# Preparing the second half's gate and gram products during the first half's tail, and moving its other pieces one tile forward

## The chip, the cores and the metric

One core of one Trainium2 chip runs the kernel. The metric is the device time of one execution in microseconds; less is better. A core has a TensorE (PE, matrix products, with its weight loads shown as PEld), a VectorE (DVE), a ScalarE (ACT), a GpSimd (POOL) and a SyncE (SP, which here issues DMAs). Each runs its own list of instructions in order, and they wait for each other on semaphores.

## The reference, cut to what matters

The input is `x`, 64 blocks of 32 tokens with 128 channels, all in fp32. One layer is computed:

```
x = x + attn(cond(x))        # cond: attention with an image slot; attn: gated delta rule, 4 heads
x = x + ffn(cond2(x))        # cond2: banded attention, 16 heads of 64; ffn: 8 experts, top 2

attn(h):
  q, k, v = silu(short_conv(h @ Wq)), silu(short_conv(h @ Wk)), silu(short_conv(h @ Wv))
  beta = sigmoid(h @ Wb);  q, k = l2norm(q), l2norm(k)
  A = -(k*beta @ k.T) * strictly_lower;  A = (I - A)^-1  by forward substitution   # the gram and "invert"
  u = A @ v;  delta = keep(q @ k.T) @ u                                            # "solved", "read_out"
  fs, fl = fir_conv(v, 7 taps), fir_conv(v, 31 taps)                               # "short", "long"
  gate = gelu(h @ W1 + b1) @ W2 + b2                                               # "gates", "sums"
  w = softmax(gate + alpha * mean(mean, std, max of each branch))
  o = w0*fs + w1*fl + w2*delta + w3*v                                              # "mixed"
  o = o * rsqrt(mean(o*o) + 1e-5) * norm_w;  return o @ Wo                         # "finish", "normalise", "out_proj"
```

## The kernel before, in words

The 2048 tokens are 16 tiles of 128. Stage 1 (`tile1`) makes `cond` for all of them. Stage 2 is `attn`, made for two halves of 1024 tokens. Stage 3 (`tile3`, 16 tiles) is `cond2` and the router's products, and the experts come last. Stage 2's first half runs among stage 1's tiles and, from about 170 to 225 us, alone. This last stretch is called the tail of the first half here. Stage 2's second half is cut into pieces, which are put between the steps of stage 3's tiles 0 to 7 (TH is 8). Then comes the second half's own tail, and tiles 8 to 15.

No scheduler orders the work: each engine's program is written out by hand. What a tile takes along stands in tables: `SECOND` for TensorE (L780) and for ScalarE (L1092, with `MIDDLE` and `LATER` at L1094), and `FILL`, `INSIDE`, `AFTER` and `END` for VectorE (L1426 to L1432). A key of a table is a tile of stage 3. Behind tile 7 stand `weight_sums`, `mixed`, `squares`, `normalise` and `residual` on VectorE (L1435 to L1438), `finish` on ScalarE (L1098) and `out_proj(1)` on TensorE (L785).

A tile of stage 3 goes as follows.

- TensorE (L743): products for the queries and the first half of the keys (`proj3`, L683), the turning of the image weights of the tile before (`image3`), the second half of the keys, then `weigh3` (L698) of the tile before, `keys3`, `scores3` (L719), `output3` of the tile before, the pieces, and `turn3`. `weigh3(t)` waits for GpSimd's `diag3(t)`, for ScalarE's copy of the image weights and for `logits3(t - 1)` of VectorE.
- ScalarE (L1025): evicts the query products (`project3s`), runs the `middle` pieces, evicts the first half of the keys, the image weights, the second half of the keys, runs the `later` pieces, then `weighed3`, `keys3s`, `softexp3`, `out3`, the pieces, and `rows3`.
- VectorE (L1371): `keys3` (L1326) lays out the keys, then `fill` pieces, `mask3` and the maximum, `pieces`, `norm3` (L1351, which ends with the transpose at L1365), `last` pieces, `logits3` (L1367) of the tile before, and `end` pieces.
- GpSimd: `diag3` of the tile before (L409) and `shift3` (L400).

In PSUM, stage 3 uses banks 0 to 5. Banks 6 and 7 go round among the pieces, in the order of the list `USES`; `take` waits until the use before in the same bank is free. The second half's convolution inputs stand in banks 0 to 5 (k in 0 and 1, q in 2 and 3, v in 4 and 5) until VectorE's `convolve` (L1181) has used them; the semaphore `b_hc` counts that. `gelus` (L936) and `silus` (L926) are ScalarE's; each change of function set costs it an ACT_TABLE_LOAD. `gram` (L638), `readings`, `short`, `long`, `solved` and `read_out` are `diagonal` products (L628): 128 small 32x32 products, each with two records in the trace.

The join of stages 2 and 3, on TensorE:

```
solved(0)
read_out(0)
out_proj(0)
pe.wait_ge(s_z2, 16)
pe.wait_ge(b_hc, 6)
SECOND = {0: (lambda h: gates(h, 0, 1, 2, 3), gram), 1: (sums,), 2: (readings, short), 3: (long,), 4: (solved,), 5: (read_out,)}
for t in range(TH):
    tile3(t, SECOND.get(t, ()))
```

## Time and profile before

| | us |
|---|---|
| median of 3 runs | 627.18 |
| lowest and highest run | 626.81 and 630.37 |
| the profiled execution's own time | 628.77 |
| its span in the profile | 625.9 |
| TensorE, VectorE, ScalarE, GpSimd busy | 424.9, 411.7, 270.9, 134.7 |

The span runs from the first to the last instruction of the profiled execution, and its own time has 2.9 us around it. All places below are microseconds from the start of the span. Busy time counts instructions in an engine, not waits, and fp32 products show as two records each. A row of the timeline gives the start, the busy time of the merged instructions, the engine, the line, the operation and, in brackets, how long the engine had been idle before and who ended that.

### The profile page before, as it was taken

The numbers are of one execution on the slowest core, as the hardware profiler recorded it, in microseconds if no ns is written. First come the engines' busy times: TensorE is split into PE (matmuls) and PEld (weight loads), VectorE is DVE, ScalarE is ACT, GpSimd is POOL, SyncE is SP. The second block draws the span as 40 slices with busy tenths as digits, with TensorE's granted clock in tenths as the row PEclk, the third lists the DMA queues.
The fourth block names the chain that finished last, engine by engine and source line by source line (L and its number), as shares of the span: only waits on it lengthen the run. The fifth ranks groups of instructions, "written<-read, shape, count | busy, mean of one in ns | idle before, by whom it ended". The sixth has DMA issues, their size and how long they took to land.

```text
span 625.9 us, 18738 instructions
## 1 busy us (share of the span) xinstructions
PE 424.9 (68%) x8196; PEld 328.0 (52%) x8196; DVE 411.7 (66%) x962; ACT 270.9 (43%) x646; POOL 134.7 (22%) x136
## 2 busy tenths in 40 slices
PE   5988786887770075985876865478788875239950
PEld 2765454545540052765766864267677765227730
DVE  0667688589999942578588887837746661614535
ACT  4345437543252345761543655176536542003410
POOL 3311101100100002012012211103222555632560
PEclk9889888796575568887886898599969996559985
DMA  9973000000000000000000000070000000111216
GB/s 293 249 176 70 2 2 1 3 3 5 3 3 1 0 1 2 2 2 6 2 3 2 4 3 1 1 269 3 2 1 3 28 18 27 43 55 41 57 36 201
DMA packets 26536, 25.39 MB, mean 41 GB/s; under 512 B 3920, under 2 KB 22576, under 8 KB 26264
## 3 DMA queue, kind: packets, MB, share of 16 engines
q1 hardware_dynamic: 24664, 20.83, 12.2%
q0 software_dynamic: 1792, 3.38, 1.7%
q8 instruction: 64, 1.05, 0.7%
q14 instruction: 16, 0.13, 0.1%
HBM read 14.61 MB, written 9.59 MB: 39 GB/s over the span
## 4 chain that ended last, share of the span: by engine, by line
PE 35%; DVE 33%; issue 13%; ACT 8%; POOL 7%; DMA 3%; SPq 0%; POOLq 0%; DVEq 0%; ACTq 0%
PE PS L688 5%; POOL xscr L423 4%; DVE AR L1181 3%; PE PS L734 3%; DVE AR L1240 3%; PE PS L827 3%; DVE AR L1238 2%; ACT AR L993 2%; PE PS L543 2%; PE PS L635 2%; PE PS L834 2%; PE PS L726 2%; DVE AR L1295 2%; PE PS L716 1%; DVE AR L1338 1%
## 5 line engine op out<-in xcount | busy, mean ns | idle before, releaser
L688 PE MATMUL PS<-XT,W 128*128 128x128 f32 x512 | 79.3, 316 | 10.7 <-ACT AR L993 7.2
L993 ACT ACTIVATE AR<-PS,W 128x128 f32<-128x128 f32 x256 | 71.5, 374 | 33.4 <-PE PS L688 33.0
L688 PEld LDWEIGHTS PS<-XT,W 128*128 128x128 f32 x512 | 73.5, 226 | 16.8 <-ACT AR L993 10.4
L400 POOL TENSOR_TENSOR AR<-AR,SM 128x544 f32<-128x544 f32 x16 | 18.9, 1183 | 214.6 <-DVE SM L1349 214.6
L409 POOL TENSOR_TENSOR AR<-AR,Cn 128x512 f32<-128x512 f32 x32 | 32.9, 1048 | 69.7 <-DVE AR L1365 69.7
L1338 DVE COPY AR<-AR 64x512 f32<-64x512 f32 x64 | 27.2, 426 | 27.7 <-ACT AR L993 26.9
L380 POOL TENSOR_TENSOR AR<-AR,SM 128x528 f32<-128x528 f32 x16 | 17.1, 1072 | 112.9 <-DVE SM L1137 112.9
L635 PE MATMUL PS<-AR 32*32 32x32 f32 x2048 | 24.3, 205 | 24.3 <-issue 24.3
L635 PEld LDWEIGHTS PS<-AR 32*32 32x32 f32 x2048 | 22.0, 116 | 29.5 <-issue 29.3
L734 PE MATMUL PS<-AR,W 128*128 128x128 f32 x256 | 37.3, 306 | 0.0
L1110 ACT ACTIVATE AR<-PS,W 128x308 f32<-128x308 f32 x32 | 16.6, 518 | 47.9 <-PE PS L827 47.9
L734 PEld LDWEIGHTS PS<-AR,W 128*128 128x128 f32 x256 | 34.2, 215 | 2.2 <-issue 0.7
L423 POOL DMA_INDIRECT xscr<-AR,SM x32 | 31.4, 981 | 15.0 <-issue 8.3
L709 PE MATMUL PS<-AR 64*64 64x64 f32 x1024 | 22.8, 241 | 16.9 <-DVE SM L1369 7.3
L1181 DVE SCALAR_TENSOR_TENSOR AR<-PS,W,AR 128x496 f32<-128x496 f32 (+2 forms) x36 | 25.5, 714 | 8.7 <-ACT AR L924 7.8
L680 PE MATMUL PS<-AR,W 128*128 128x512 f32 x8 | 7.6, 1101 | 34.6 <-DVE AR L1317 34.6
L709 PEld LDWEIGHTS PS<-AR 64*64 64x64 f32 x1024 | 20.1, 152 | 20.6 <-issue 18.5
L462 POOL DMA_INDIRECT yscr<-AR,SM x24 | 22.8, 951 | 31.9 <-DVE AR L1553 26.2
L726 PE MATMUL PS<-AR 128*32 128x68 f32 x1024 | 20.2, 228 | 8.8 <-DVE AR L1338 7.9
L1369 DVE TENSOR_TENSOR SM<-PS,W 128x8 f32<-128x8 f32 x16 | 2.6, 163 | 34.8 <-ACT AR L1023 34.8
L1015 ACT ACTIVATE AR<-PS 128x512 f32<-128x512 f32 x32 | 17.4, 598 | 17.3 <-PE PS L709 17.2
L1240 DVE TENSOR_TENSOR AR<-AR 128x30 f32<-128x30 f32 (+14 forms) x60 | 23.1, 385 | 2.1
(237 smaller groups left out, 990.9 us busy)
## 6 DMA issues: line engine op xcount, KB each, us to landing
AR<-fc SPq DMA_DIRECT2D x2, 2048.0 KB, 11.3
W<-w SPq DMA_DIRECT2D x1, 3702.5 KB, 14.7
xscr<-AR SPq DMA_DIRECT2D x1, 2451.0 KB, 21.6
yscr<-AR SPq DMA_DIRECT2D x8, 256.0 KB, 4.5
AR<-yscr SPq DMA_DIRECT2D x8, 256.0 KB, 4.6
AR<-xscr SPq DMA_DIRECT2D x16, 64.5 KB
XT<-xT SPq DMA_DIRECT2D x4, 256.0 KB, 9.0
out<-AR SPq DMA_DIRECT2D x4, 256.0 KB, 2.3
```

The source lines that it names most:

```text
L409: pool.tensor_tensor(PTd[:, h], PTc.rearrange("p (h o q) -> p h o q", h=H3, o=1)[:, h].broadcast_to([P, H3 // 2, 2, L]), cs("jm2").rearran ...
L423: pool.indirect_dma_start(out=xscr, out_offset=bass.IndirectOffsetOnAxis(ap=sI[:, s * T + t:s * T + t + 1], axis=0), in_=Y[:, t, :], in_of ...
L462: pool.indirect_dma_start(out=yscr, out_offset=bass.IndirectOffsetOnAxis(ap=gI[0:b - a, 3 * e + s:3 * e + s + 1], axis=0), in_=YO[0:b - a, ...
L635: ins = mm(PS[o, b, 32 * i:32 * i + 32], lhs[o, 16 * c + i, :], rhs[o, 16 * c + i, :], start=True, stop=True)
L688: ins = mm(PS[:, c // 4, (c % 4) * P:(c % 4 + 1) * P], wt(name, c * P, (c + 1) * P), x, start=True, stop=True)
L709: ins = mm(PS[o:o + 64, 4 + f, (h // 2) * 64:(h // 2 + 1) * 64], kt3[64 * f:64 * f + 64, 64 * h:64 * h + 64], PTd[64 * f:64 * f + 64, h].r ...
L726: ins = mm(PS[32 * j:32 * j + 32, 2 + c // 4, (c % 4) * 68:(c % 4 + 1) * 68], qs[:, c, 32 * j:32 * j + 32], kx3[:, c, j].rearrange("p h k ...
L734: ins = mm(bank(4, P), wt("wo3", c * P, (c + 1) * P), aT3[:, c, :], start=False, stop=(c == C3 - 1))
L993: ins = A(dst[:, c, :], PS[:, c // 4, (c % 4) * P:(c % 4 + 1) * P], ACT.Identity, bias=wt(bias, c, c + 1))
L1181: ins = dve.scalar_tensor_tensor(out=y[:, :, s:L], in0=x[:, :, 0:L - s], scalar=wt("cw" + name, 3 - s, 4 - s), in1=y[:, :, s:L], op0=ALU.m ...
L1240: link(dve.tensor_tensor(X[:, j + 1:L, 0:j], X[:, j + 1:L, 0:j], u, ALU.add))
L1338: ins = dve.tensor_copy(kx3[o, c, :, f, 1:L + 1], kpl[o, c].rearrange("p c (j n) -> p c j n", j=J))
```

## The change

Six things change.

1. TensorE makes `gates(1)` and `gram(1)` between `read_out(0)` and `out_proj(0)`, no longer in tile 0. ScalarE's `gelus(1)` and the first four `silus(1)` are put between the steps of `finish(0)`, which is split into `finish_square` and `finish_roots`. VectorE's `gram_turned(1)` comes just ahead of tile 0.
2. The gelu results of the second half get a place of their own (`g1T[1]`).
3. `out_proj(0)` writes banks 2 and 3 and no longer has a turn in banks 6 and 7. It waits for `b_hc` 4, and two new semaphores, `b_op` and `b_res`, tie it to `residual(0)`.
4. Tile 0 starts on the first half of the residual (`b_res` 1). The wait for the last convolution (`b_hc` 6) moves into tile 1, and `scores3(0)` waits for `b_res` 2.
5. `sums` goes to tile 0, and every other piece of the second half one tile forward, on all three engines.
6. `weight_sums` and `mixed(1, 1)` go into tile 6, `squares` and `normalise` into tile 7, with ScalarE's two `finish_square(1)` in the middle of tile 7 and `finish_roots(1)` behind its softmax. `out_proj(1)` and `residual(1)` stay behind tile 7.

```diff
@@ -156,7 +156,7 @@
         tmp = br(14336, 256)
-        g1T = br(12288, 2 * NH).rearrange("p (m n) -> p m n", m=2)
+        g1T = [x.rearrange("p (m n) -> p m n", m=2) for x in (br(12288, 2 * NH), br(0, 2 * NH))]
         sqq = S[0]
@@ -234,8 +234,8 @@
         (b_tap, b_hp, b_hc, b_silu, b_sq, b_vt, b_vtc, b_inv, b_st, b_bn, b_vb, b_tm, b_dev, b_dd, b_ddsq,
-         b_dsq, b_lm, b_std, b_stds, b_ee, b_exp, b_mix, b_osq, b_oms, b_ors, b_on) = (sem(f"b_{n}") for n in (
-             "tap hp hc silu sq vt vtc inv st bn vb tm dev dd ddsq dsq lm std stds ee exp mix osq oms ors on").split())
+         b_dsq, b_lm, b_std, b_stds, b_ee, b_exp, b_mix, b_osq, b_oms, b_ors, b_on, b_op, b_res) = (sem(f"b_{n}") for n in (
+             "tap hp hc silu sq vt vtc inv st bn vb tm dev dd ddsq dsq lm std stds ee exp mix osq oms ors on op res").split())
         (c_q, c_qs, c_k, c_ks, c_kx, c_t, c_ts, c_s, c_s1, c_mx, c_s3, c_p, c_pn, c_ptc, c_pie, c_ptd, c_pit, c_pits, c_pv, c_at,
@@ -254,7 +254,9 @@
             USES += [(half, "g1", n) for n in range(4)]
-            USES += [(half, n, c) for n in ("gn", "st", "at", "fs", "fl", "u", "o", "op") for c in range(2)]
+            USES += [(half, n, c) for n in ("gn", "st", "at", "fs", "fl", "u", "o") for c in range(2)]
+            if half:
+                USES += [(half, "op", c) for c in range(2)]
         JOINED = ("st", "gn")
@@ -649,7 +651,7 @@
                     for m in range(2):
-                        mm(bank(b), wt("gw2E", m * P, (m + 1) * P), g1T[:, m, cols], start=False, stop=False)
+                        mm(bank(b), wt("gw2E", m * P, (m + 1) * P), g1T[half][:, m, cols], start=False, stop=False)
                     filled(mm(bank(b), cs("hmE"), sqq[:, cols], start=False, stop=True), half, "st", c)
@@ -674,10 +676,14 @@
             def out_proj(half):
+                if half == 0:
+                    pe.wait_ge(b_hc, 4)
                 for c in range(2):
                     pe.wait_ge(b_on, 2 * half + c + 1)
-                    b = take(half, "op", c)
-                    filled(mm(bank(b), wt("opT"), OT[:, c * NC:(c + 1) * NC], start=True, stop=True), half, "op", c)
+                    if half:
+                        filled(mm(bank(take(half, "op", c)), wt("opT"), OT[:, c * NC:(c + 1) * NC], start=True, stop=True), half, "op", c)
+                    else:
+                        mm(bank(2 + c), wt("opT"), OT[:, c * NC:(c + 1) * NC], start=True, stop=True).then_inc(b_op, 1)

@@ -742,12 +748,16 @@
                 if t < T:
-                    if t % (T // CH) == 0:
-                        await_freed(pe, t // TH, "op", t // 4 % 2)
+                    if t % (T // CH) == 0 and t < TH:
+                        pe.wait_ge(b_res, t // 4 + 1)
+                    elif t % (T // CH) == 0:
+                        await_freed(pe, 1, "op", t // 4 % 2)
                     if t >= 1:
...
                     proj3(t, "wk3", c_k, range(C3 // 2))
+                if t == 1:
+                    pe.wait_ge(b_hc, 6)
                 if t >= 1 and t != TH:
@@ -756,6 +766,8 @@
                     keys3(t)
+                    if t == 0:
+                        pe.wait_ge(b_res, 2)
                     scores3(t)
@@ -774,10 +786,11 @@
             read_out(0)
+            gates(1, 0, 1, 2, 3)
+            gram(1)
             out_proj(0)
             pe.wait_ge(s_z2, 16)
-            pe.wait_ge(b_hc, 6)
-            SECOND = {0: (lambda h: gates(h, 0, 1, 2, 3), gram), 1: (sums,), 2: (readings, short), 3: (long,), 4: (solved,), 5: (read_out,)}
+            SECOND = {0: (sums,), 1: (readings, short), 2: (long,), 3: (solved,), 4: (read_out,)}
             for t in range(TH):
@@ -937,7 +950,7 @@
                     b = await_full(act, half, "g1", n)
-                    freed(A(g1T[:, m, c * NC:(c + 1) * NC], bank(b), ACT.Gelu, bias=wt("gb1", m, m + 1)), half, "g1", n)
+                    freed(A(g1T[half][:, m, c * NC:(c + 1) * NC], bank(b), ACT.Gelu, bias=wt("gb1", m, m + 1)), half, "g1", n)

@@ -977,10 +990,11 @@

-            def finish(half):
-                for g in range(2):
-                    act.wait_ge(b_mix, 2 * half + g + 1)
-                    A(chunk(OS, g), chunk(O, g), ACT.Square).then_inc(b_osq, 1)
+            def finish_square(half, g):
+                act.wait_ge(b_mix, 2 * half + g + 1)
+                A(chunk(OS, g), chunk(O, g), ACT.Square).then_inc(b_osq, 1)
+
+            def finish_roots(half):
                 for g in range(2):
@@ -1086,16 +1100,20 @@
             taps(1, *HEAD[1])
-            for rest in (solved, variances, delta_square, delta_root, gate_exp, finish):
+            for rest in (solved, variances, delta_square, delta_root, gate_exp):
                 rest(0)
-            silus(1, *HEAD[1][:4])
-            SECOND = {0: (gelus, lambda h: silus(h, *HEAD[1][4:])), 1: (by_channel, norms), 2: (lambda h: filtered(h, 0, "fs"),), 3: (lambda h: filtered(h, 1, "fl"),), 4: (solved,),
-                      5: (variances,), 6: (delta_square,)}
-            MIDDLE, LATER = {7: (delta_root,)}, {7: (gate_exp,)}
+            gelus(1)
+            finish_square(0, 0)
+            silus(1, *HEAD[1][:2])
+            finish_square(0, 1)
+            finish_roots(0)
+            silus(1, *HEAD[1][2:4])
+            SECOND = {0: (lambda h: silus(h, *HEAD[1][4:]), norms), 1: (by_channel, lambda h: filtered(h, 0, "fs")), 2: (lambda h: filtered(h, 1, "fl"),), 3: (solved,),
+                      4: (variances,), 5: (delta_square,), 7: (finish_roots,)}
+            MIDDLE, LATER = {6: (delta_root,), 7: (lambda h: finish_square(h, 0), lambda h: finish_square(h, 1))}, {6: (gate_exp,)}
             for t in range(TH):
...
             image3s(TH - 1)
-            finish(1)
             for t in range(TH, T + 1):
@@ -1318,9 +1336,17 @@
                 for c in range(2):
-                    b = await_full(dve, half, "op", c)
                     n = 2 * half + c
-                    freed(dve.tensor_tensor(XT[:, n * NC:(n + 1) * NC], XT[:, n * NC:(n + 1) * NC], bank(b), ALU.add), half, "op", c)
+                    if half:
+                        b = await_full(dve, half, "op", c)
+                    else:
+                        dve.wait_ge(b_op, c + 1)
+                        b = 2 + c
+                    ins = dve.tensor_tensor(XT[:, n * NC:(n + 1) * NC], XT[:, n * NC:(n + 1) * NC], bank(b), ALU.add)
+                    if half:
+                        freed(ins, half, "op", c)
+                    else:
+                        ins.then_inc(b_res, 1)

@@ -1423,19 +1449,17 @@
             convolve(1, ("v", 1))
-            FILL = {2: (lambda h: invert(h, 1, 4),), 3: (lambda h: invert(h, 14, 16),), 4: (lambda h: invert(h, 24, 27),)}
-            INSIDE = {2: (lambda h: invert(h, 4, 8),), 3: (lambda h: invert(h, 16, 19),), 4: (lambda h: invert(h, 27, 31), inverse_turned),
-                      5: (deviations,), 6: (delta_peak,), 7: (lambda h: mixed(h, 0),)}
-            AFTER = {0: (gram_turned, v_turned), 1: (lambda h: stats(h, 2), sums_turned), 2: (readings_out, lambda h: invert(h, 8, 14)),
-                     3: (scaled, lambda h: invert(h, 19, 24)), 4: (lambda h: stats(h, 0, "fs"), lambda h: stats(h, 1, "fl")), 5: (spreads, delta_means),
-                     6: (delta_spread,)}
-            END = {1: (scale_system, mask_system), 6: (logits,)}
+            gram_turned(1)
+            FILL = {1: (lambda h: invert(h, 1, 4),), 2: (lambda h: invert(h, 14, 16),), 3: (lambda h: invert(h, 24, 27),)}
+            INSIDE = {1: (lambda h: invert(h, 4, 8),), 2: (lambda h: invert(h, 16, 19),), 3: (lambda h: invert(h, 27, 31), inverse_turned),
+                      4: (deviations,), 5: (delta_peak,), 6: (lambda h: mixed(h, 0),), 7: (squares,)}
+            AFTER = {0: (sums_turned, v_turned, lambda h: stats(h, 2)), 1: (readings_out, lambda h: invert(h, 8, 14)),
+                     2: (scaled, lambda h: invert(h, 19, 24)), 3: (lambda h: stats(h, 0, "fs"), lambda h: stats(h, 1, "fl")), 4: (spreads, delta_means),
+                     5: (delta_spread,), 6: (weight_sums, lambda h: mixed(h, 1)), 7: (normalise,)}
+            END = {0: (scale_system, mask_system), 5: (logits,)}
             for t in range(TH):
                 tile3(t, INSIDE.get(t, ()), FILL.get(t, ()), AFTER.get(t, ()), END.get(t, ()))
-            weight_sums(1)
-            mixed(1, 1)
-            for rest in (squares, normalise, residual):
-                rest(1)
+            residual(1)
```

## Rows read from the trace of the kernel before

**Rows 1.** The chain that ended last, page, part 4: shares of the span by engine.

```profile
PE 35%; DVE 33%; issue 13%; ACT 8%; POOL 7%; DMA 3%; SPq 0%; POOLq 0%; DVEq 0%; ACTq 0%
```

**Rows 2.** Windows: stretch, length, busy us (instructions) of each engine, TensorE clock, DMA.

```profile
191.00:218.00 27.00, 0.10 (x1) 0.10 (x1) 25.53 (x43) 8.88 (x12) 0.00 (x0) 0.50 0.00 0
...
262.00:269.00 7.00, 7.00 (x20) 3.18 (x19) 5.09 (x10) 4.09 (x4) 2.34 (x3) 1.00 0.00 0
...
393.00:402.00 9.00, 1.78 (x65) 1.59 (x57) 8.18 (x15) 2.23 (x4) 0.55 (x1) 0.50 0.00 0
```

**Rows 3.** Timeline, 202 to 225 us: start, busy us, engine, line, operation, idle before.

```profile
202.24 0.31 ACT L978 ACTIVATE SM<-SM 128x128 f32<-128x128 f32 x1 [1.83 <-DVE SM L1290]
...
208.84 0.63 ACT L983 ACTIVATE AR<-AR 128x512 f32<-128x512 f32 x1 [6.28 <-DVE AR L1299]
...
216.21 1.28 ACT L931 ACT_TABLE_LOAD   x1
...
217.50 1.67 ACT L931 ACTIVATE AR<-AR 128x512 f32<-128x512 f32 x3
...
217.90 3.78 PE L680 MATMUL PS<-AR,W 128*128 128x512 f32 x4 [27.37 <-DVE AR L1317]
...
221.47 1.27 DVE L1323 TENSOR_TENSOR XT<-XT,PS 128x512 f32<-128x512 f32 x2
...
224.99 6.22 PE L688 MATMUL PS<-XT,W 128*128 128x128 f32 x32 [3.30 <-DVE AR L1181]
```

**Rows 4.** Timeline, tile 0: scores, last gate products, the turning of the gram.

```profile
233.60 1.16 PE L726 MATMUL PS<-AR 128*32 128x68 f32 x64
...
240.29 3.66 PE L626 MATMUL PS<-hT,W 128*128 128x512 f32 x4 [3.62 <-ACT AR L940]
...
250.37 1.25 DVE L1196 STREAM_TRANSPOSE AR<-PS 128x1024 f32<-128x1024 f32 x1 [9.40 <-PE PS L635]
```

**Rows 5.** Timeline, tile 1 up to the scores of tile 2.

```profile
265.65 1.18 DVE L1253 TENSOR_REDUCE SM<-AR 128x32 f32<-128x1024 f32 x1
...
268.92 1.25 DVE L1202 STREAM_TRANSPOSE AR<-PS 128x1024 f32<-128x1024 f32 x1 [0.75 <-PE PS L653]
...
272.84 0.21 DVE L1210 STREAM_TRANSPOSE SM<-SM 128x32 f32<-128x32 f32 x1
...
279.59 1.15 PE L726 MATMUL PS<-AR 128*32 128x68 f32 x64
```

**Rows 6.** Timeline, the 32x32 products of `read_out(0)` (`diagonal`): first and last piece.

```profile
183.26 1.81 PE L635 MATMUL PS<-AR 32*32 32x32 f32 x116 [0.73 <-issue]
...
190.11 0.42 PE L635 MATMUL PS<-AR 32*32 32x32 f32 x12 [1.52 <-issue]
```

**Rows 7.** Timeline, tile 6: scores, and the last step of its softmax.

```profile
367.08 1.16 PE L726 MATMUL PS<-AR 128*32 128x68 f32 x64
...
373.81 0.70 DVE L1365 STREAM_TRANSPOSE AR<-AR 128x512 f32<-128x512 f32 x1
```

**Rows 8.** Timeline, tile 7 and the tail behind it, up to tile 8.

```profile
378.37 1.12 ACT L993 ACTIVATE AR<-PS,W 128x128 f32<-128x128 f32 x4
...
380.69 1.15 PE L726 MATMUL PS<-AR 128*32 128x68 f32 x64
...
383.37 3.39 DVE L1295 TENSOR_TENSOR AR<-AR,SM 128x512 f32<-128x512 f32 x4
...
391.79 0.80 DVE L1304 SCALAR_TENSOR_TENSOR SM<-SM 128x32 f32<-128x32 f32 x1
...
392.69 2.04 PE L709 MATMUL PS<-AR 64*64 64x64 f32 x64 [1.41 <-POOL AR L409]
...
397.26 0.69 DVE L1299 TENSOR_TENSOR AR<-AR 128x512 f32<-128x512 f32 x1
...
401.96 3.78 PE L680 MATMUL PS<-AR,W 128*128 128x512 f32 x4 [7.22 <-DVE AR L1317]
...
405.53 2.91 PE L688 MATMUL PS<-XT,W 128*128 128x128 f32 x16
```

## The prediction

> **What bounds the kernel now.** I read the page's chain first: TensorE has 35% of it and VectorE 33% [rows 1], so no engine is the bound throughout and each stage must be read alone. The windows come next. From 191 to 218 us TensorE is busy 0.10 of 27 us while VectorE is busy 25.53; from 393 to 402 us it is busy 1.78 of 9 and VectorE 8.18. In both its granted clock is 0.50, the lower level of 1.2 GHz; in 262 to 269, seven busy microseconds, it is 1.00, or 2.4 GHz [rows 2]. So there are two stretches, one in each half's tail, in which VectorE alone sets the pace. The timeline then shows what ends each. The first ends with `out_proj(0)` at 217.90 after 27.37 idle, the residual at 221.47, and tile 0's first product at 224.99, released by the last convolution [rows 3]. Tile 0 has its scores at 233.60; behind them stand the gate products, where TensorE waits for ScalarE's gelus, and the gram, whose turning by VectorE starts only at 250.37 after 9.40 idle [rows 4]. That long tile is the target, and there TensorE is late, not VectorE. The second tail runs from tile 7's scores at 380.69 to tile 8's first product at 405.53 [rows 8].
>
> All places below are in the profiled execution, whose own time is 628.77 us. I forecast a difference from it and take that from the median, 627.18, which lies 1.6 lower.
>
> **The first tail.** `gate_exp(0)` ends at 202.55 [rows 3]. A table load of 1.28 brings ScalarE to 203.8. The gate products 0 and 1 can be made while TensorE idles. Products 2 and 3 wait for the first gelus and take 3.66 together at the low clock [rows 4], so the last gelu is through at about 209.0. `finish_square(0, 0)` waited until 208.84 before and takes 0.63: 209.6. Another load of 1.28 and two silus of 0.56 (1.67 for three) follow [rows 3]: 212.0. The gram takes as long as `read_out(0)`, 183.26 to 190.53, or 7.3 [rows 6], and ends at 219.3. The second `finish_square` and the roots come no later, as their input from VectorE is unchanged. So the gram costs `out_proj(0)` 1.4 (219.3 for 217.90), and its 3.78 then ends at 223.1. The first residual is still ready by then and tile 0 starts at 223.3, for 224.99. TensorE has then worked almost without a pause since 212 at the cost of short issue gaps, so I expect the clock to be up sooner than in the 6.22 us of the first 32 records [rows 3], and count 1.1 for it. The scores of tile 0 come at 230.9, that is 2.7 earlier. Bounds: 1.0 earlier if a stall in the gram is longer, 4.3 if out_proj isn't delayed and the clock is at its upper level from the start. VectorE's `gram_turned(1)` (1.25 and a reciprocal) and the last convolution lie ahead of the key layout, which waits for ScalarE's evictions anyway; without that cover they would cost 1.6. The DMAs are not touched, but the two 2 MB loads of SP's queue, behind `out_proj(1)`'s release, start as much earlier as tile 8.
>
> A rule speaks against this place, as the change adds switches of ScalarE's function set ahead of the gram. The row shows a load of 1.28 at 216.21 and the first silu at 217.50, right behind it [rows 3]. The Trainium skill (ScalarE: Activation LUTs, What ACT_TABLE_LOAD costs) has each switch at 2.66 us, as a drain follows the load. This trace shows no such drain. By the rule the gram would start 2.8 later, which is a rival below.
>
> **Tile 0 and the shift.** TensorE is free at 232.0. `sums` takes 7.0, as its 16 records of 512 columns fill the window 262 to 269 [rows 2]: 239.0. VectorE's softmax is 7.4 behind the scores (367.08 to 374.51) [rows 7], at 238.3, so `sums` ends last. Its turning takes 1.6, then `v_turned` (a transpose as wide as L1202's 1.25) and `stats` (two reductions of 1.18 and a scaling) [rows 5]: 244.4. Before, VectorE waited here for ScalarE's `norms` until 272.84, 3.9 behind the start of the turning [rows 5]; now the reductions hide this. From `scale_system` to the next scores is 6.75 (272.84 to 279.59) [rows 5]. The scores of tile 1 come at 251.1, I take 251.0, and they stand where those of tile 2 did at 279.59: **28.6 earlier**. Bounds 26.0 and 30.2, by the start of tile 0 and one microsecond of order within it.
>
> Tiles 1 to 5 now carry what tiles 2 to 6 did, with `by_channel` (2 us of ScalarE) one place later, beside the readings, whose products take twice that. I count nothing. If that cover is gone it costs 2. So tile 6's scores come at 380.69 - 28.6 = 352.1.
>
> **Tile 6, which has grown.** Before, `mixed(1, 0)`, the softmax, `weight_sums` and `mixed(1, 1)` followed tile 7's scores and ended at 397.95, 17.3 behind them [rows 8]. Now they follow tile 6's, in the same order. What is new is what queues behind. ScalarE's `finish_square(1, 1)` waits for them in the middle of tile 7, and behind it on that queue stand four evictions (1.12), the image weights (0.3) and four more evictions. TensorE's `weigh3(6)` waits for those image weights and for `logits3(5)`, which now come after `mixed(1, 1)`. So it starts 17.3 + 0.63 + 1.12 + 0.3 = 19.3 behind the scores and takes 2.04 at the low clock, as at 392.69 [rows 8]. `keys3` adds 1.5 (8 records at the 0.19 each of rows 3's 6.22 for 32). Scores of tile 7: 352.1 + 22.9 = 375.0. Below, VectorE alone would bind: 17.3 + 2.3 for the key layout = 19.6. Above, 26, with the second evictions exposed and VectorE's operations held up as the 0.80 of L1304 is.
>
> **Tile 7, and what is left of the tail.** `squares` fits before the exponential is back. The softmax ends 7.4 behind the scores [rows 7]. `normalise` is twice a reciprocal of 0.25, a multiplication of 0.69 (as L1299) and a transpose of 0.71: 3.3. It now runs beside GpSimd's `diag3`. Four multiplications beside GpSimd took 3.39, where four at 0.69 are 2.76 [rows 8], so I add 0.6 to each round: 11.9. `logits3(6)` makes it 12.1. `weigh3(7)` waits for that and takes 2.04 again, as TensorE was idle: 14.1. From the first `out_proj(1)` to tile 8's first product is 3.6 (401.96 to 405.53) [rows 8]: **17.7** for 24.8 before. Bounds 15.0 (no contention, full clock) and 20.
>
> For the contention the Trainium skill (SBUF — State Buffer, Who interferes with whom) has the operation that issues second wait for the other's whole instruction. That would be up to 2.0 in place of my 1.2, and the sum 0.8 higher.
>
> **Sum.** -28.6 + 22.9 + (17.7 - 24.8) = **-12.8**. Time: 627.2 - 12.8 = **614.4 us**. Tile 8 starts at 392.7. Behind it nothing changes and I count no gain or loss. With all low bounds it is -20.4, with all high ones -5.9.
>
> **Rivals.**
> A. *More than that.* The clock stays at its upper level through tiles 6 and 7, so `weigh3` takes about 1 instead of 2 in both and `keys3` 1, and the image weights hide behind VectorE. For: tiles 0 to 5 keep TensorE busy. Against: 0.50 in the second tail [rows 2]. -18: 609.
> B. *The tail's work moves but isn't hidden.* VectorE is the bound in both tails [rows 2], and none of its operations is removed. If tile 6 costs 26.5 and tile 7 with the tail 21.5, -28.6 + 26.5 - 3.3 = -5.4: 621.8, within 1%.
> C. *The switch drains,* by the rule above. The gram ends at 222.1, the output product at 225.9, tile 0 starts 2.8 later, with the clock gain lost: -8.9, 618.3.
> D. *It doesn't do what it says.* The gram isn't ready until ScalarE's roots and the third silu are through (218), and the idle stretch stays empty. Then the gram ends at 225.5 and `out_proj(0)` at 229.3; tile 0 starts 4.5 later than before: -28.6 + 7.2 and the rest as forecast gives -5.6: 621.6.
> E. *Slower: TensorE falls to its lower clock in tiles 8 to 15.* The place is the restart at tile 8, which now follows two tiles with long pauses. The 2 levels show twice the time for the same columns (3.78 for four records of 512 columns [rows 8], 7.0 for sixteen [rows 2]). The chain has 35% of 625.9, 219 us, in TensorE. From 12.8 us of it changing level the gain is gone, and from 19 it is slower by 1%; with 22 it is 636. Against: tile 8's products are the same and followed a 0.50 stretch before too.
>
> **Chances.** Forecast 0.62 (its own range 610 to 618), A 0.17, B 0.09, C 0.05, D 0.03, E 0.04. The measurement tells about 1%, 6.3 us, from no change. Faster by over 1% (below 620.9) are the forecast, A and C: 0.84, and a third of B: 0.87. Within 1%: 0.09. Slower: 0.04. The range is 608 to 621: it leaves out the best corner of A, most of B and D, and E.
>
> **What would show it.** Right: `gram` rows between 212 and 220 and no gelus in tile 0; tile 0's scores near 231, tile 1's near 251, a constant 28.6 up to tile 6's at 352; a pause of TensorE before `weigh3(6)` ended by ScalarE or VectorE; tile 7's scores near 375, tile 8's first product near 393. Wrong: a drain behind the loads before the gram; tile 7's scores before 371 or behind 379; a TensorE clock below before's in tiles 8 to 15. The forecast falls if tile 0 is held by something other than `sums`, or if tile 6 takes over 26.

## The result and the profile after

The changed kernel takes 607.41 us, the median of four runs (604.33 to 611.38), and the kernel before 626.99 in its four. The ratio is 0.9686 with a 95% interval of 0.9636 to 0.9735: 19.6 us or 3.1% faster. The forecast was 614.4, or 12.8 faster, with a range of 608 to 621. So the direction and the place were right and the size was not; the time lies 0.6 below the range. The profiled execution took 606.37, its span is 604.2.

The page's chain after, for [rows 1]:

```profile
DVE 35%; PE 33%; issue 13%; POOL 7%; ACT 7%; DMA 3%; SPq 1%; POOLq 0%; DVEq 0%; ACTq 0%
```

The windows of the first tail, for [rows 2] (stretch, length, busy us of PE, PEld, DVE, ACT and POOL, clock, DMA):

```profile
199.00:214.00 15.00, 7.29 (x260) 4.82 (x260) 14.00 (x26) 10.39 (x15) 0.00 (x0) 0.61 0.01 2
214.00:219.00 5.00, 3.81 (x16) 1.15 (x6) 4.83 (x10) 2.81 (x5) 0.00 (x0) 0.57 0.00 0
219.00:224.00 5.00, 4.21 (x32) 3.80 (x32) 4.47 (x9) 3.35 (x13) 0.00 (x0) 1.00 0.02 3
```

TensorE is busy 7.3 of the 15 us from 199 on, where it had 0.10 of 27 before. From 219 on its clock is at 1.00. The timeline of the same stretch, up to tile 0's scores, for [rows 3]:

```profile
201.52 3.52 PE L628 MATMUL PS<-hT,W 128*128 128x512 f32 x4 [8.11 <-ACT AR L953]
...
206.39 1.28 ACT L944 ACT_TABLE_LOAD   x1
207.69 1.15 ACT L944 ACTIVATE AR<-AR 128x512 f32<-128x512 f32 x2
...
208.89 3.41 PE L637 MATMUL PS<-AR 32*32 32x32 f32 x236 [3.85 <-ACT AR L944]
...
213.64 0.53 PE L637 MATMUL PS<-AR 32*32 32x32 f32 x20 [1.34 <-issue]
...
214.90 3.64 PE L686 MATMUL PS<-AR,W 128*128 128x512 f32 x4 [0.73 <-DVE AR L1335]
...
218.39 1.27 DVE L1345 TENSOR_TENSOR XT<-XT,PS 128x512 f32<-128x512 f32 x2
...
219.21 2.02 PE L694 MATMUL PS<-XT,W 128*128 128x128 f32 x16 [0.67 <-DVE XT L1345]
...
226.08 1.15 PE L732 MATMUL PS<-AR 128*32 128x68 f32 x64
```

`gate_exp(0)` ends at 199.46 here. The set for the silus is loaded at 206.39 and the silus follow at 207.69, with no drain between. The gram starts 9.4 behind `gate_exp(0)`, as forecast, and runs from 208.89 to 214.17, that is 5.3 us and not 7.3: its first 236 records ran in one piece. `out_proj(0)` starts when VectorE has its input, so the gram costs it nothing. Tile 0's first product follows the first residual at once, and in this execution at the upper clock. Its scores come 26.6 behind the end of `gate_exp(0)`, where it was 31.05 before (202.55 to 233.60).

Tile 0 and the scores of tile 1, for [rows 5]:

```profile
234.41 1.25 DVE L1220 STREAM_TRANSPOSE AR<-PS 128x1024 f32<-128x1024 f32 x1 [0.96 <-PE PS L655]
...
239.84 0.21 DVE L1228 STREAM_TRANSPOSE SM<-SM 128x32 f32<-128x32 f32 x1
...
245.19 1.48 PE L732 MATMUL PS<-AR 128*32 128x68 f32 x64
```

`sums` ends at 234.3 and its turning begins, tile 1's scores follow 10.8 later. Tile 0 takes 19.1, where the forecast had 20.1. Up to `scale_system` it went as forecast (13.8 behind the scores for 13.5). From there to the next scores it is 5.4 (239.84 to 245.19), where the row of before had 6.75: there VectorE's key layout still waited 0.52 for ScalarE's evictions, here it does not. Tiles 6 and 7, for [rows 7, 8]:

```profile
346.99 1.15 PE L732 MATMUL PS<-AR 128*32 128x68 f32 x64
...
363.56 0.69 DVE L1317 TENSOR_TENSOR AR<-AR 128x512 f32<-128x512 f32 x1
...
364.29 0.63 ACT L995 ACTIVATE AR<-AR 128x512 f32<-128x512 f32 x1 [7.79 <-DVE AR L1317]
...
366.19 1.98 PE L715 MATMUL PS<-AR 64*64 64x64 f32 x64 [7.83 <-ACT AR L1019]
...
370.00 2.04 PE L732 MATMUL PS<-AR 128*32 128x68 f32 x64
...
378.45 1.50 DVE L1334 TENSOR_TENSOR AR<-AR,SM 128x512 f32<-128x512 f32 x1
...
382.22 0.13 DVE L1395 TENSOR_TENSOR SM<-PS,W 128x8 f32<-128x8 f32 x1
...
382.61 1.98 PE L715 MATMUL PS<-AR 64*64 64x64 f32 x64 [4.60 <-DVE SM L1395]
...
384.52 2.48 PE L684 MATMUL PS<-AR,W 128*128 128x512 f32 x4
...
386.92 2.05 PE L694 MATMUL PS<-XT,W 128*128 128x128 f32 x16
```

`mixed(1, 1)` ends 17.3 behind tile 6's scores (346.99 to 364.25), `finish_square(1, 1)` follows on ScalarE, and `weigh3(6)` starts after 7.83 idle, 19.2 behind the scores (forecast 19.3), at the low clock. Tile 6 takes 23.0 (forecast 22.9). In tile 7 one multiplication of `normalise` takes 1.50 beside GpSimd, `weigh3(7)` waits for `logits3(6)` and starts 12.6 behind the scores (forecast 12.1). Tile 8's first product still comes 16.9 behind them (forecast 17.7), as the clock rises during the output product: 2.48 where it was 3.78.

From scores to scores, in us, by the start of `scores3` in the timelines (the last column is tile 7's scores to tile 8's):

| profile | tile 0 | 1 | 2 | 3 | 4 | 5 | 6 | 7 |
|---|---|---|---|---|---|---|---|---|
| before | 24.8 | 21.2 | 26.2 | 20.3 | 21.5 | 19.5 | 13.6 | 32.5 |
| before_again | 25.0 | 21.5 | 26.4 | 19.3 | 24.8 | 19.5 | 13.6 | 32.5 |
| changed | 19.1 | 25.6 | 19.1 | 22.0 | 20.6 | 14.5 | 23.0 | 23.8 |
| changed_again | 19.1 | 24.5 | 20.1 | 22.3 | 19.8 | 13.6 | 23.0 | 24.5 |

Tiles 1 to 5 of the changed kernel carry what tiles 2 to 6 did. The length that differs most between the two profiles of the same kernel stands in tile 4: 21.5 in the first and 24.8 in the second.

### The profile page after: what moved, and what is told of

Same layout as the page of the kernel before. It is cut to its first block, busy times and chain, and to the rows that moved or that the text cites. A ratio compares the mean times of both kernels' runs of the same rounds, so it can differ in the third digit from the quotient of the medians.

```text
span 604.2 us, 18739 instructions
## 1 busy us (share of the span) xinstructions
PE 422.9 (70%) x8196; PEld 324.8 (54%) x8196; DVE 413.2 (68%) x962; ACT 271.2 (45%) x646; POOL 135.0 (22%) x136
## 3 DMA queue, kind: packets, MB, share of 16 engines
q1 hardware_dynamic: 24664, 20.83, 12.6%
## 4 chain that ended last, share of the span: by engine, by line
DVE 35%; PE 33%; issue 13%; POOL 7%; ACT 7%; DMA 3%; SPq 1%; POOLq 0%; DVEq 0%; ACTq 0%
POOL xscr L425 4%; PE PS L694 3%; DVE AR L1258 3%; PE PS L740 3%; DVE AR L1199 3%; PE PS L840 3%; DVE AR L1256 3%; ACT AR L1007 2%; PE PS L545 2%; PE PS L732 2%; PE PS L847 2%; DVE AR L1313 2%; PE PS L637 2%; DVE AR L1364 2%; PE PS L715 2%
## 5 line engine op out<-in xcount | busy, mean ns | idle before, releaser
L694 PE MATMUL PS<-XT,W 128*128 128x128 f32 x512 | 74.7, 302 | 9.3 <-ACT AR L1007 8.6
L694 PEld LDWEIGHTS PS<-XT,W 128*128 128x128 f32 x512 | 68.6, 212 | 15.9 <-ACT AR L1007 12.0
L637 PE MATMUL PS<-AR 32*32 32x32 f32 x2048 | 26.1, 213 | 26.3 <-issue 22.4
L637 PEld LDWEIGHTS PS<-AR 32*32 32x32 f32 x2048 | 23.9, 125 | 31.0 <-issue 25.6
L425 POOL DMA_INDIRECT xscr<-AR,SM x32 | 31.4, 980 | 14.9 <-issue 8.3
L1199 DVE SCALAR_TENSOR_TENSOR AR<-PS,W,AR 128x496 f32<-128x496 f32 (+2 forms) x36 | 25.5, 714 | 9.8 <-ACT AR L937 8.9
L464 POOL DMA_INDIRECT yscr<-AR,SM x24 | 22.8, 950 | 32.0 <-DVE AR L1577 26.2
L732 PE MATMUL PS<-AR 128*32 128x68 f32 x1024 | 22.0, 238 | 9.2 <-DVE AR L1364 7.9
L1372 DVE SCALAR_TENSOR_TENSOR AR<-PS,Cn 128x272 f32<-128x272 f32 x32 | 12.6, 435 | 19.9 <-PE PS L732 19.8
L732 PEld LDWEIGHTS PS<-AR 128*32 128x32 f32 x1024 | 18.1, 118 | 13.6 <-issue 11.7
L1029 ACT ACTIVATE AR<-PS 128x512 f32<-128x512 f32 x32 | 17.4, 598 | 14.4 <-PE PS L715 14.2
## 6 DMA issues: line engine op xcount, KB each, us to landing
W<-w SPq DMA_DIRECT2D x1, 3702.5 KB, 14.5
```

Source lines behind the costliest of these rows:

```text
L425: pool.indirect_dma_start(out=xscr, out_offset=bass.IndirectOffsetOnAxis(ap=sI[:, s * T + t:s * T + t + 1], axis=0), in_=Y[:, t, :], in_of ...
L464: pool.indirect_dma_start(out=yscr, out_offset=bass.IndirectOffsetOnAxis(ap=gI[0:b - a, 3 * e + s:3 * e + s + 1], axis=0), in_=YO[0:b - a, ...
L637: ins = mm(PS[o, b, 32 * i:32 * i + 32], lhs[o, 16 * c + i, :], rhs[o, 16 * c + i, :], start=True, stop=True)
L694: ins = mm(PS[:, c // 4, (c % 4) * P:(c % 4 + 1) * P], wt(name, c * P, (c + 1) * P), x, start=True, stop=True)
L732: ins = mm(PS[32 * j:32 * j + 32, 2 + c // 4, (c % 4) * 68:(c % 4 + 1) * 68], qs[:, c, 32 * j:32 * j + 32], kx3[:, c, j].rearrange("p h k ...
L1199: ins = dve.scalar_tensor_tensor(out=y[:, :, s:L], in0=x[:, :, 0:L - s], scalar=wt("cw" + name, 3 - s, 4 - s), in1=y[:, :, s:L], op0=ALU.m ...
```

## The experiments

All ratios are against the kernel before on the same chip. Where an interval is given, it is the 95% interval.

| run | median us (runs) | before | ratio |
|---|---|---|---|
| changed_again | 607.36 (6) | 629.77 | 0.9656 [0.9619, 0.9693] |
| changed_third | 607.66 (6) | 627.18 | 0.9668 [0.9622, 0.9715] |
| before_again | 629.97 (1) | 629.77 | |
| fill_only | 615.04 (4) | 629.77 | 0.9769 [0.9721, 0.9817] |
| old_tail | 608.44 (4) | 629.77 | 0.9631 [0.9574, 0.9688] |
| squares_behind | 607.55 (4) | 628.35 | 0.9615 [0.9533, 0.9697] |
| unblocked | 600.73 (6) | 630.23 | 0.9548 [0.9499, 0.9598] |
| unblocked_2 | 602.26 (6) | 627.18 | 0.9595 [0.9559, 0.9631] |
| late_start | 609.43 (4) | 630.23 | 0.9671 [0.9613, 0.9729] |
| gram_behind | 610.17 (5) | 630.23 | 0.9683 [0.9627, 0.9738] |
| before_warm | 625.67 (4) | 630.23 | unclear |
| before_warm_through | 624.53 (4) | 628.35 | 0.9889 [0.9812, 0.9966] |
| before_padded | 620.23 (4) | 628.35 | 0.9888 [0.9796, 0.9981] |
| before_padded_2 | 620.90 (6) | 627.18 | 0.9906 [0.9866, 0.9947] |
| changed_padded | 613.02 (4) | 628.35 | 0.9732 [0.9625, 0.9838] |
| changed_padded_2 | 612.48 (6) | 627.18 | 0.9768 [0.9730, 0.9805] |

Single executions of one kernel lie up to 11 us apart, so differences of 2 us between two medians of four runs decide nothing. There the profile does, by the length of one tile. It also shows where the executions differ. This table cuts each profile at the start of `gate_exp(0)` and at tile 8's first product. The change touches the middle column alone.

| profile | up to `gate_exp(0)` | from there to tile 8 | behind |
|---|---|---|---|
| before, before_again | 202.2, 201.4 | 203.3, 206.0 | 217.6, 217.6 |
| changed, changed_again, changed_third | 199.2, 198.7, 198.8 | 187.8, 188.5, 188.0 | 214.5, 213.4, 212.5 |
| fill_only | 203.9 | 190.4 | 215.2 |
| old_tail | 204.5 | 183.7 | 218.1 |
| unblocked, unblocked_2 | 198.3, 203.4 | 181.4, 179.9 | 212.6, 213.9 |
| before_padded, before_padded_2 | 201.3, 201.7 | 200.1, 199.7 | 212.7, 217.3 |
| changed_padded, changed_padded_2 | 198.7, 203.2 | 191.2, 192.0 | 213.0, 212.5 |

Two profiles of one kernel differ by up to 5.1 in the first column and 4.6 in the last, but by at most 1.5 in the middle one, or 2.7 for before.

**The same kernels again.**

> The changed kernel once more, as it is. In its first profile 16.3 us of the gain lie between the end of gate_exp(0) and the scores of tile 11, which the change touches, and about 5.5 lie in stretches with the same instructions: 3.1 before gate_exp(0) and 2.4 in tile 11, with different granted clocks. Theory 1 (those 5.5 are chance, from where the clock happens to fall in an execution): the gain over many rounds is 15 to 18, and in the new profile the place of gate_exp(0) and the length of tile 11 differ from the first profile's. Theory 2 (the change makes them): the gain stays at 19 to 22, gate_exp(0) ends near 199.5 and tile 11 to 12 is 13.8 again.

> The kernel before once more, with a profile. Theory 1 (chance): gate_exp(0) ends anywhere from 199 to 203 and the distance of the scores of tiles 11 and 12 anywhere from 13.8 to 16.3. Theory 2: 202.5 and 16.3 again.

The gain stays: 22.4 here, 19.5 in changed_third. So it is no chance, and the theory of 15 to 18 fell in its number. But `gate_exp(0)`, ahead of which nothing is changed, started at 198.7 and 201.4 here and at 203.9 and 204.5 in fill_only and old_tail, which share that code, and unblocked has 198.3 in one execution and 203.4 in the other. So the 3.1 us before it go with the execution and not with the change. In the middle column the change is worth 16.5 (means of 204.6 and 188.1). What the times show beyond that, 3 to 6 us, lies in stretches whose instructions it leaves as they are, and no run here says how much of it would stay over many executions. Tile 11 took 16.3 again in before and 14.8 in changed_again, 14.7 in before_warm, so it goes with neither kernel.

**Only the first tail filled.** The pieces of the tiles and the second tail are those of before.

```diff
-SECOND = {0: (sums,), 1: (readings, short), 2: (long,), 3: (solved,), 4: (read_out,)}
+SECOND = {1: (sums,), 2: (readings, short), 3: (long,), 4: (solved,), 5: (read_out,)}
...
-                     5: (delta_spread,), 6: (weight_sums, lambda h: mixed(h, 1)), 7: (normalise,)}
+AFTER = {0: (v_turned,), 1: (lambda h: stats(h, 2), sums_turned), 2: (readings_out, lambda h: invert(h, 8, 14)),
```

> Only the gates and the gram go into the first tail, with the earlier start of tile 0; all other pieces stay in their tiles and the second tail is as before. My theory: tile 0's scores come 4.4 earlier than before and tile 0 shrinks from 24.8 to 14.5, the length of a tile with little in it, and all else shifts: 14.7 faster, 612. Rival (it pays only with the shift, because tile 0 is then held by the silus and the turning of v): 8 faster or less.

It took 615.04, 14.7 below before, and tile 0 took 14.4. By the times that is two thirds of the whole gain, by the middle column more: 14.2 of 16.5. The rest comes with the shift of the pieces; the second tail, hidden as it is here, takes time instead (old_tail below).

**How tile 0 starts.** Four runs. late_start has the old wait back in front of tile 0, gram_behind has the gram behind the output product. The two others are the kernel before with products that nobody reads.

```diff
+pe.wait_ge(b_hc, 6)                       # late_start, behind out_proj(0)
...
-gram(1)                                   # gram_behind
 out_proj(0)
+gram(1)
...
+for c in range(2):                        # before_warm, ahead of out_proj(0)
+    await_freed(pe, 0, "o", c)
+pe.wait_ge(b_mix, 1)
+for n in range(6):
+    mm(bank(6 + n % 2), wt("gw1T", 0, P), hT[:, 2 * NC:3 * NC], start=True, stop=True)
...
+pe.wait_ge(b_hc, 2)                       # before_warm_through has these too, behind out_proj(0)
+for n in range(5):
+    mm(bank(n % 2), wt("gw1T", 0, P), hT[:, 2 * NC:3 * NC], start=True, stop=True)
```

> The changed kernel, but tile 0 waits for the last convolution (b_hc 6) again, as before. It undoes the earlier start alone. Theory 1 (clock and start each carry a part): tile 0's first product 2.6 later than in the changed kernel and its scores 2 to 2.6 later; gate_exp(0) to scores 29.2 for 26.9. The time is 2 to 2.6 higher. Theory 2 (the start is all): 31.2, and 4.4 higher.

> The changed kernel, but the gram comes behind out_proj(0), no longer ahead of it. TensorE then makes it between the output product and tile 0: by its 5.3 us there (7.3 at the low clock) tile 0's start moves from 219.2 to about 224 to 226, and the scores 5 to 6 later. Rival (the gram isn't on the path, since ScalarE and VectorE set tile 0): less than 2 later.

> The kernel before, plus six products of 512 columns that nobody reads, made by TensorE in the first tail from mixed(0, 0) on (about 205 to 215 us). Theory 1 (the filled tail gives back time of itself, because TensorE enters out_proj(0) and tile 0 at its upper clock): from the end of gate_exp(0) to tile 0's scores 1.5 to 2 less than the 31.2 of before, and the time 1.5 to 2 lower. Theory 2 (the earlier start of tile 0 makes the whole of the 4.4): the distance stays at 31.2, or grows by what the products delay out_proj(0).

> The kernel before with the six unread products of before_warm, and five more between out_proj(0) and tile 0, so that TensorE has no pause there. In before_warm the clock was up for out_proj(0), but 4.35 us of waiting followed and tile 0's 32 records took 6.72 at the low clock. Theory 1 (the clock counts only if it is up when tile 0 starts): tile 0's first product at its place of before, 22.7 behind the start of gate_exp(0), or up to 0.5 later, its first 16 records in 2.0 without a break, and the scores 29.7 behind gate_exp(0)'s end where before has 31.1: 1.4 to 1.6 earlier. Theory 2 (tile 0 is held by ScalarE's evictions at either clock): 31.1.

The timeline of late_start around tile 0's start, and windows of its output product and of the 5 us at tile 0's start in changed_again:

```profile
219.03 3.75 PE L686 MATMUL PS<-AR,W 128*128 128x512 f32 x4 [0.47 <-DVE AR L1336]
...
226.02 6.59 PE L694 MATMUL PS<-XT,W 128*128 128x128 f32 x32 [3.24 <-DVE AR L1200]
...
234.87 1.16 PE L732 MATMUL PS<-AR 128*32 128x68 f32 x64
...
219.00:223.00 4.00, 3.75 (x4) 1.12 (x4) 3.86 (x7) 1.95 (x4) 0.00 (x0) 0.50 0.00 0
...
219.00:224.00 5.00, 5.00 (x26) 5.00 (x27) 4.04 (x8) 2.29 (x8) 0.00 (x0) 0.54 0.01 3
```

TensorE worked until 222.8 and then waited 3.24. Tile 0's 32 records took 6.59 and the scores stand 31.6 behind the start of `gate_exp(0)` at 203.27, where the changed kernel has 26.9. Undoing the start undid 4.7 against the changed kernel's first profile. 2.7 of it is tile 0's first product (22.75 behind the start of `gate_exp(0)` for 20.06), as theory 1 had it. The rest is the clock, and it stood at 0.50 already during the output product, ahead of the wait. Against changed_again, whose clock was low at this place too, the scores come 3.0 later. So this run doesn't show that the wait brings the clock down. before_warm comes nearer to it. The clock was up for its output product, then came 4.35 us of waiting, and the 32 records took 6.72, at a clock of 0.55 from 224 to 231. The timeline of before_warm_through:

```profile
223.00 5.36 PE L785 MATMUL PS<-hT,W 128*128 128x512 f32 x10
...
228.19 1.95 PE L688 MATMUL PS<-XT,W 128*128 128x128 f32 x16
...
234.99 1.15 PE L726 MATMUL PS<-AR 128*32 128x68 f32 x64
```

Without the pause the first 16 records took 1.95, and from tile 0's first product to its scores it was 6.8, where before has 8.6 [rows 3, 4]. That is the clock's price: 1.8; the changed kernel's two profiles have 6.9 and 8.5 for the same distance, or 1.65. The products themselves ran on too long and delayed tile 0 by 1.5 against my 0.5, so the scores come 31.0 behind the start of `gate_exp(0)` for 31.4 in before. In the changed kernel the clock is up at this place in some executions only. changed_again had 0.54 from 219 to 224 and its scores 28.6 behind the start of `gate_exp(0)`. Of the ten profiles with this first tail, five have them 26.9 behind and five 28.5 to 28.8.

gram_behind has its scores 34.2 behind, 7.3 more than the changed kernel's first profile and 5.6 more than changed_again, and its gram (221.4 to 227.5) stands wholly on the path. The rival was less than 2. Its median lies only 2 to 3 above those of the changed kernel, a difference that so few executions don't decide.

**The second tail and tiles 6 and 7.** old_tail puts all of it behind tile 7 again. squares_behind and unblocked keep it in the tiles.

```diff
-MIDDLE, LATER = {6: (delta_root,), 7: (lambda h: finish_square(h, 0), lambda h: finish_square(h, 1))}, {6: (gate_exp,)}
+MIDDLE, LATER = {6: (delta_root,)}, {6: (gate_exp,), 7: (lambda h: finish_square(h, 0), lambda h: finish_square(h, 1))}
...
+                if t in (6, 7):           # unblocked has this too, ahead of the last pieces
+                    logits3(t - 1)
```

> The changed kernel, but weight_sums, mixed(1, 1), squares and normalise, with ScalarE's part, stay behind tile 7 as before. My theory, from the forecast's mechanism: in the changed kernel tile 6 takes 23.0, as ScalarE's evictions for tile 7 wait behind finish_square(1, 1) and weigh3(6) behind both; here it takes about 16, and from tile 7's scores to tile 8's first product 19.4 instead of 16.9. So 4.5 faster than the changed kernel. Rival (taking the tail into tiles 6 and 7 is a gain, as it was meant): 3 to 6 slower than the changed kernel.

> Only the first of the two edits of unblocked: ScalarE's finish_square(1, 0) and (1, 1) go behind the evictions of tile 7, and logits3 stays behind the large pieces. My theory: the evictions leave, but weigh3(6) still waits for logits3(5) behind mixed(1, 1), 17.3 behind tile 6's scores, and so tile 6 takes 17.3 + 2.0 + 2.0 + 0.3 = 21.6 for 23.0 and 18.6 with both edits; tile 7 stays as in the changed kernel. 1.4 faster than the changed kernel. Rival (the evictions alone hold tile 6): 18.6 to 19.6.

> The changed kernel with two orders changed. ScalarE's finish_square(1, 0) and (1, 1) go behind the evictions of tile 7 (they were ahead of the second half of them), and VectorE makes logits3(5) and logits3(6) ahead of the large pieces of tiles 6 and 7, no longer behind them. My theory (what queues behind mixed(1, 1) and normalise is what tiles 6 and 7 cost): tile 6 takes 19.6 instead of 23.0, as VectorE alone binds it, and tile 7's scores to tile 8's first product take 15.3 instead of 17. So 5 faster than the changed kernel, 602.5. Rival (VectorE binds there in any case): within 1 us of the changed kernel.

> unblocked once more. By the waits in tiles 6 and 7, whose sum was 4.4 + 1.5 in the first profile: 6 faster than the changed kernel, 26 to 28 faster than before.

The timeline of unblocked, tile 6's scores, `weigh3(6)` and tile 7's scores:

```profile
345.70 1.15 PE L732 MATMUL PS<-AR 128*32 128x68 f32 x64
...
357.71 0.69 PE L715 MATMUL PS<-AR 64*64 64x64 f32 x32 [0.64 <-POOL AR L411]
...
364.30 2.04 PE L732 MATMUL PS<-AR 128*32 128x68 f32 x64 [3.96 <-DVE AR L1364]
```

`weigh3(6)` starts 12.0 behind the scores, where it was 19.2, and at the upper clock (0.69 for half its records). Tile 7's scores then wait only for VectorE's key layout, and tile 6 takes 18.6. From tile 7's scores to tile 8 it is 15.4. The kernel takes 600.73 and 602.26: 5.4 to 6.6 less than changed_third and changed_again. It is the fastest version here. squares_behind took 21.4 for tile 6 (expected 21.6) and shows that the evictions alone are 1.6 of it; the rest was `logits3(5)` behind the large pieces. Its time can't be told from the changed kernel's. old_tail took 14.6 for tile 6 and 21.5 to tile 8, 3.9 less in sum than the changed kernel by these rows. The middle column says the same: 183.7 for 187.8 to 188.5. Its four runs lie between 602.8 and 611.2, so the 4.5 expected is not shown by the time. So hiding the tail in this order cost some 4 us by the rows and gained nothing in the time. In the order of unblocked it gains 2 to 4 by the rows (181.4 and 179.9 for 183.7).

**The place of the small products in the stream.** `solved(1)` in before_again, by the timeline:

```profile
332.84 1.71 PE L635 MATMUL PS<-AR 32*32 32x32 f32 x111 [4.16 <-issue]
...
336.75 1.92 PE L635 MATMUL PS<-AR 32*32 32x32 f32 x128 [2.20 <-issue]
...
340.21 0.44 PE L635 MATMUL PS<-AR 32*32 32x32 f32 x17 [1.53 <-issue]
```

And in changed_again:

```profile
299.08 2.57 PE L637 MATMUL PS<-AR 32*32 32x32 f32 x175 [4.14 <-issue]
...
302.93 1.29 PE L637 MATMUL PS<-AR 32*32 32x32 f32 x81 [1.28 <-issue]
```

The 256 records take 7.8 us in the one and 5.1 in the other, and most of the difference is one pause named issue. The pieces break 128 records apart. Two kernels with 32 small unread products in the idle stretch behind `read_out(0)`, 64 records, move all that follows against these places:

```diff
 read_out(0)
+pe.wait_ge(b_hc, 2)
+for n in range(32):
+    mm(PS[0:32, 0, 0:32], hT[0:32, 0:32], hT[0:32, 0:32], start=True, stop=True)
```

> The changed kernel with 32 more products of 32x32 that nobody reads, in the idle stretch behind read_out(0): 64 records more in TensorE's stream, all that follows stands 64 places later. In before, solved(1) ran as 111, 128 and 17 records with two pauses named issue (tile 4 took 24.8 in before_again), in the changed kernel as 175 and 81 with one (its tile 3 took 22.0 to 22.3). Theory 1 (the pauses are tied to places in the stream, 128 records apart, and the moves have shifted solved(1) against them): here solved(1) runs as 111, 128, 17 again and tile 3 takes 24.4; read_out(1) runs as 174 and 82, and tile 4 goes from 20 to 19.3. Theory 2 (the pauses come from the work beside it): 175 and 81, and 22.0, as in the changed kernel.

> The kernel before with the same 32 small products at the same place. Theory 1: solved(1) runs as 175 and 81, and tile 4 takes 22.0 for 24.8; readings and short run with one pause each, and tile 2 takes 25.5 for 26.3; in all 3 faster than before. Theory 2: the same pieces as before, and no difference.

> before_padded once more. Place in the stream: solved(1) again as 175 and 81, the scores of tile 0 to those of tile 7 in 144 to 145 where before took 147.1 and 150.0, and 3 to 6 faster than before with the interval below 1. Chance: the distance anywhere in 144 to 150 and no difference in the time.

> changed_padded once more. Place in the stream: readings in 240 and 16, short in 112, 128 and 16, tile 1 above 26.5, and from tile 0's scores to tile 7's 146 where the changed kernel took 143.9 and 142.4; 2 to 4 slower than the changed kernel of this call. Chance: within 1 of it.

> The changed kernel, third time, as the measure for the other three. 20 to 22 faster than before (0.965 to 0.968); tile 0's scores to tile 7's 142 to 144.

`solved(1)` in before_padded, by the timeline:

```profile
328.84 2.22 PE L635 MATMUL PS<-AR 32*32 32x32 f32 x175 [4.68 <-issue]
...
332.39 1.29 PE L635 MATMUL PS<-AR 32*32 32x32 f32 x81 [1.33 <-issue]
```

It has the changed kernel's pieces, 175 and 81, and takes 4.8 us. Tile 4 takes 21.7 and 22.3 in the two runs, tile 2 24.4 and 25.5 for 26.2 and 26.4. In changed_padded_2, and in the first profile of before, it came as 239 and 17:

```profile
305.20 3.42 PE L637 MATMUL PS<-AR 32*32 32x32 f32 x239 [4.14 <-issue]
...
310.05 0.44 PE L637 MATMUL PS<-AR 32*32 32x32 f32 x17 [1.43 <-issue]
...
333.82 3.42 PE L635 MATMUL PS<-AR 32*32 32x32 f32 x239 [4.13 <-issue]
...
338.40 0.44 PE L635 MATMUL PS<-AR 32*32 32x32 f32 x17 [1.16 <-issue]
```

So there one step of my expectation failed. The places are those of before, but the pause at 111 didn't come, and tile 3 kept 21.6. The loss came in tile 1, where the readings and short stand: 27.2 and 26.9 for 24.5 to 25.6, and the rest in small sizes around. From tile 0's scores to tile 7's the padded changed kernel takes 146.3 and 147.1 for 142.1 to 143.9, the padded before 144.7 and 143.4 for 147.1 and 150.0. The gram of the first tail moved by exactly the 64 records, from 236 and 20 to 172 and 84:

```profile
208.58 2.56 PE L637 MATMUL PS<-AR 32*32 32x32 f32 x172 [3.76 <-ACT AR L947]
...
212.60 1.39 PE L637 MATMUL PS<-AR 32*32 32x32 f32 x84 [1.47 <-issue]
```

So the places were held as meant. From the readings to `read_out(1)` the first pieces are 177, 176, 240, 175 and 239 records in before_padded and 176, 176, 240, 175 and 238 in the changed kernel, and 240, 112, 176, 239 and 174 in changed_padded where before has 241, 112, 176, 239 and 175.

The traces also say what the pauses are. Each holds 64 or 65 DMA packets of 16384 bytes and of the kind "instruction" on queue 8. Part 3 of before_again's page (packets, MB, share):

```profile
q8 instruction: 65, 1.06, 0.7%
```

Around `solved(1)` they stand so, in us:

| profile | `solved(1)` starts | packets, from start to landing | next product after the pause |
|---|---|---|---|
| before_again | 332.84 | 333.89 to 335.31; 337.91 to 338.93 | 336.75; 340.21 |
| before | 333.82 | 328.29 to 329.25; 336.06 to 337.15 | none; 338.40 |
| changed_again | 299.08 | 300.57 to 301.74 | 302.93 |
| before_padded | 328.84 | 330.09 to 331.03 | 332.39 |

The products go on 1.2 to 1.4 us after a packet has landed. In before the first packet had landed before `solved(1)` began, and there the pause at 111 is missing. In all 18 profiles together the `diagonal` products behind 175 us have 187 pauses of over 1 us. In 184 of them such a packet starts near the stop, from 1.3 ahead of it to 0.8 behind it, and in 174 the products go on 1.2 to 1.6 behind its landing.

The times agree. The padding makes before 6.3 us faster (627.18 to 620.90, interval 3.3 to 8.4) and the changed kernel 4.8 slower (607.66 to 612.48). At the places of before, the change brings 627.18 - 612.48 = 14.7. At the other places it brings 620.90 - 607.66 = 13.2. The 19.5 measured beside them are these 13 to 15 and some 5 to 6 that the change gets by moving the small products against the pauses. The middle column gives less for both: 13.0 and 11.8 with the places held, and 3.5 to 4.7 for the places.

## Why the prediction missed, by its own steps

- **What bounds the kernel.** Right for the first tail, with TensorE idle and at its lower clock, and for the long tile 0: filling the tail was two thirds of the gain or more. The second tail paid nothing in the order that was forecast.
- **The first tail.** Forecast 2.7 earlier, within 1.0 to 4.3. Measured 4.4 in the first profile and 2.8 in changed_again, against the forecast's own profile. The gram's size failed (5.3 for 7.3), and with it the delay of `out_proj(0)`, which is none. The clock is up for tile 0 in some executions only, which is 1.6 to 1.8 of those 4.4; that 2.8 lies so near the 2.7 is luck, as the start was 2.7 earlier by itself, where the sum had 1.7 for the start and 1.1 for the clock. The drain behind a table load, rival C, is not there.
- **Tile 0.** Forecast 20.1, measured 19.1 in all three profiles. The term that was too large is the 6.75 from `scale_system` to the scores.
- **Tiles 1 to 5, "I count nothing".** This step failed. In the forecast's own profile the sum looks right (101.1 for 101.8), since that execution of before happened to have `solved(1)` with one short pause. In before_again the same stretch takes 103.6, and in the changed kernel 100.0 to 101.8. I took the moved pieces at the length they had in one profile, and their length depends on where they stand against the instruction blocks of TensorE's stream. By the padding runs that is 5 to 6 us of the time and 3.5 to 4.7 by the rows, the largest single error of the forecast. Part of it lies in tile 0 of before, which held the gram: 24.8 and 25.0, padded 23.6 and 22.2.
- **Ahead of `gate_exp(0)` and behind tile 8, "I count no gain or loss".** The profiles of the changed kernel are 2 to 3 us shorter ahead and 3 to 5 shorter behind. The runs show stretches of this size between two executions of one kernel, so this is no effect of the change that they could show, but a term that one profile of before can't hold.
- **Tile 6.** 22.9 forecast, 23.0 measured, with `weigh3(6)` where it was said to be. The waits named as its cause were its cause: without them it takes 18.6.
- **Tile 7 and the tail.** 17.7 forecast, 16.9 to 17.5 measured. In the first profile the contention with GpSimd held one round and not two, but the softmax ended 8.3 behind the scores for 7.4; what brought it below the forecast is the clock at the output product, 2.4 to tile 8's first product for 3.6.
- **Sum.** 12.8 forecast; 13.2 to 14.7 measured with the places held fixed (11.8 and 13.0 by the rows), 19.5 to 22.4 as the kernels stand. Rival A had nearly this size (18) by a clock that stays up in tiles 6 and 7, and this is not what happened: `weigh3` ran at 1.98 in both. D and E did not occur. Nor did B's sizes (26.5 and 21.5), though old_tail shows that the tail's work was not hidden for nothing. TensorE's clock was no lower behind tile 8's start, 0.97 for 0.94 in the first 107 us, and from tile 8's scores to tile 15's it took 96.5 to 96.7 for 98.8 and 98.9; before_padded has 96.5 too, so this isn't the change's.
- **The range.** The forecast's own low bounds add up to 20.4, or 606.8, and would have held the 607.4; the range was cut off at 608. Its high bounds add up to -26.0 + 26 - 4.8 = -4.8 and not to -5.9. Neither end had a term for what one profile can't show: how the same code differs from execution to execution and from place to place.

What stays open: why an instruction block arrives ahead of the products in one execution and among them in the next, what makes the stretch up to `gate_exp(0)` 5 us longer in some executions, and the 2 to 3 us by which single medians of the same kernel moved from one comparison to the next.

## What to carry to other kernels

Fill the stretch where one engine alone sets the pace with products from behind it in the program, and then look at what queues behind the piece that you moved: here evictions and a tiny add behind a large piece cost 5 to 6 us, and two reordered lines brought them back. Ahead of a forecast take two profiles of the same kernel; a stage whose length differs between them has a cause that the plan doesn't name. Where hundreds of tiny products follow each other, a change that moves them in the program changes their time too, so a comparison needs a padded twin before the whole difference is put down to the new order, and the packets of kind instruction in the trace say whether the pauses are fetches.
